# A graph network of four layers: edge loads cut at 112, 15 and 1 partitions, and a first node stage without GpSimd

**Profile.** The page is one execution under the profiler, slowest core; times in us unless marked ns, Lnnn a source line. Parts: engine busy times, 40 slices in busy tenths (PEclk is TensorE's granted clock), DMA queues, the critical chain, the costliest instruction groups (busy, mean ns, idle before and its releaser), DMA issues. The chain is left out here.

```text
span 4848.5 us, 77182 instructions
## 1 busy us (share of the span) xinstructions
PE 3264.2 (67%) x17572; PEld 2667.8 (55%) x17572; DVE 2991.6 (62%) x13412; ACT 2211.5 (46%) x4711; POOL 2819.5 (58%) x2373
## 2 busy tenths in 40 slices
PE   0433333356666377776999998889995566656699
PEld 0433333345555255554666666579994445545599
DVE  1666666667676488885665555556665555555477
ACT  0322222234333266765544444456663333333598
POOL 2577777768888422223777777600005777777543
PEclk9766666656556599998999999989997666666799
DMA  6444444446666655552667777667762333333587
GB/s 248 90 92 91 91 88 91 91 103 146 147 145 149 177 174 173 177 176 91 143 148 149 150 151 152 131 204 217 217 205 47 46 45 45 45 45 45 144 274 236
DMA packets 434315, 652.02 MB, mean 134 GB/s; under 512 B 68752, under 2 KB 223270, under 8 KB 432783
## 3 DMA queue, kind: packets, MB, share of 16 engines
q1 hardware_dynamic: 275966, 468.85, 29.5%
q0 software_dynamic: 156800, 154.58, 22.6%
q10 hardware_dynamic: 1296, 26.16, 1.3%
HBM read 364.71 MB, written 284.62 MB: 134 GB/s over the span
## 5 line engine op out<-in xcount | busy, mean ns | idle before, releaser
L652 POOL DMA_INDIRECT sums<-edges_total,edges_scatter_to x784 | 1240.6, 1582 | 292.8 <-issue 229.6
L637 POOL DMA_INDIRECT edges_rows<-x,edges_index x784 | 752.9, 960 | 785.8 <-DVE edges_index L666 548.4
L146 DVE BATCH_NORM_STATS2 edges_stats<-edges_rows 128x6 f32<-128x128 f32 x1176 | 267.2, 282 | 808.5 <-DMA edges_rows<-x,edges_index 554.4
L814 PE MATMUL edges_p_tail<-edges_msg,edges_equal 128*128 128x256 f32 (+1 forms) x1960 | 446.4, 402 | 296.7 <-DVE edges_equal L796 227.7
L196 ACT ACTIVATE edges_rows<-edges_rows,edges_shift,edges_rstd 128x128 f32<-128x128 f32 x1176 | 468.0, 480 | 330.6 <-DVE edges_shift L182 209.8
L814 PEld LDWEIGHTS edges_p_tail<-edges_msg,edges_equal 128*128 128x128 f32 x1960 | 391.3, 256 | 401.9 <-DVE edges_equal L796 287.6
L637 POOL DMA_INDIRECT edges_rows<-in_x,edges_index x392 | 375.0, 957 | 232.4 <-DVE edges_index L666 113.8
L814 PE MATMUL edges_p_tot<-edges_msg,edges_equal 128*128 128x129 f32 (+1 forms) x1960 | 410.6, 399 | 9.9 <-DVE edges_equal L796 6.3
L943 PE MATMUL edges_p_turned<-ident,edges_rows 128*128 128x128 f32 x196 | 54.1, 431 | 534.4 <-ACT edges_rows L196 534.4
L814 PEld LDWEIGHTS edges_p_tot<-edges_msg,edges_equal 128*128 128x128 f32 x1960 | 398.3, 312 | 21.1 <-issue 17.0
L1728 POOL TENSOR_TENSOR nodes_base<-nodes_x,c 128x512 f32<-128x512 f32 x98 | 124.5, 1271 | 464.4 <-DVE nodes_x L1783 464.4
(11 more groups left out here) (269 smaller groups left out, 8466.7 us busy)
## 6 DMA issues: line engine op xcount, KB each, us to landing
sums<-zeros SPq DMA_DIRECT2D x192, 264.0 KB
nodes_t<-sums SPq DMA_DIRECT2D x196, 258.0 KB, 2.8
x<-nodes_done SPq DMA_DIRECT2D x196, 256.0 KB, 2.9
nodes_x<-x SPq DMA_DIRECT2D x196, 256.0 KB, 3.1
nodes_t<-sums SPq DMA_DIRECT2D x98, 512.0 KB, 3.6
sums<-zeros ACTq DMA_DIRECT2D x9, 2838.0 KB, 41.9
sums<-zeros SPq DMA_DIRECT2D x192, 133.0 KB
sums<-zeros SPq DMA_DIRECT2D x192, 132.0 KB
```

What stands on the lines that cost most here:

```text
L146: ins = dve.bn_stats(stats[:, k, :], x)
L637: pool.indirect_dma_start(rows[:, b, j, :], None, of[:, :], bass.IndirectOffsetOnAxis(ap=index[:, b, j:j + 1], axis=0)).then_inc(s.gathere ...
L652: pool.indirect_dma_start(table[:, :], bass.IndirectOffsetOnAxis(ap=s.to[:, b, j:j + 1], axis=0), s.total[:, b, j, :], None, compute_op=AL ...
L814: ins = pe.matmul(to(j), pairs(s.equal[:, b % 2, :], k)[:, j * P:(j + 1) * P], messages(k), start=(k == j), stop=(k == J - 1))
```

**Timings so far.**

- time, median of 3 runs: 4848.71 us (4848.23 to 4850.59)
- the profiled execution: 4850.21 us, span 4848.5 us
- busy over the span: PE 67%, PEld 55%, DVE 62%, ACT 46%, POOL 58%
- 1750 to 2100 us (`nodes1`), busy: PE 268.85, DVE 286.38, ACT 246.72, POOL 74.98 of 350 us
- the same stretch: granted TensorE clock 0.93, DMA share 0.55, 177 GB/s

**Reference program.**

```python
x = x + elu(sum0 / rowsum)                          # end of layer 0
h = jnp.maximum(_layernorm(x, axis=-1), 0.0)        # (x - m) / sqrt(v + 1e-5)
pooled = segment_sum(msg, dst)                      # by the edge stage before
h = (1.0 + eps) * h + pooled
h = relu(_bn(h @ Wm1 + bm1, g1, b1, m1, v1)) @ Wm2 + bm2
x = x + _bn(h, g2, b2, m2, v2)                      # folded into Wm2 and the bias c2
```

**Modification.** The edge arrays are loaded as transfers of 112, 15 and 1 partitions instead of 127 and 1. In `nodes1` VectorE adds the bias c2 and GpSimd has no block. The roots are cut in three: VectorE makes the variances, ScalarE gives exp(-0.5 ln v) two turns behind the last group of the four, and VectorE refines it by one Newton step. VectorE's final sum runs one turn later and first in its turn; the store goes a turn later too.

```diff
+EVEN_P = FULL_P // 16 * 16
...
+def of_edges(to, of, width):
+
+
+    row = ET * width
+    parts = [(0, EVEN_P, row), (EVEN_P, FULL_P, row), (FULL_P, FULL_P + 1, REST * width)]
+    return [(to[lo:hi, 0:n], of[lo * row:lo * row + (hi - lo) * n].rearrange("(p t) -> p t", t=n))
+            for lo, hi, n in parts]
...
-        first_loads += [(to[0:FULL_P, :], of[0:FULL_P * ET].rearrange("(p t) -> p t", t=ET)),
-                        (to[FULL_P:FULL_P + 1, 0:REST], of[FULL_P * ET:E].rearrange("(p t) -> p t", p=1))]
+        first_loads += of_edges(to, of, 1)
...
-    q.graph_loads = [
-        (g.ew[0:FULL_P, :], ew[0:FULL_P * ET].rearrange("(p t) -> p t", t=ET)),
-        (g.ew[FULL_P:FULL_P + 1, 0:REST], ew[FULL_P * ET:E].rearrange("(p t) -> p t", p=1)),
-        (g.ef[0:FULL_P, :], ef[0:FULL_P * ET, :].rearrange("(p t) d -> p (t d)", t=ET)),
-        (g.ef[FULL_P:FULL_P + 1, 0:REST * 16], ef[FULL_P * ET:E, :].rearrange("(p t) d -> p (t d)", p=1))]
+    q.graph_loads = of_edges(g.ew, ew, 1) + of_edges(g.ef, ef.rearrange("e d -> (e d)"), 16)
...
-                pipeline(sp, NODE_GROUPS, [(1, reload), (7, reload_t1), (9, store)], NR, loops)
+                pipeline(sp, NODE_GROUPS, [(1, reload), (7, reload_t1), (10, store)], NR, loops)
...
-            @block.gpsimd
-            def _(pool):
-                def add_bias(i, b):
-                    grp = NR * i + b
-                    pool.wait_ge(x1_ready, grp + 1)
-                    if later(i, b, NR):
-                        pool.wait_ge(out_ready, NR * (i - 1) + b + 1)
-                    pool.tensor_tensor(base[:, b, :, :], x1[:, b, :, :], g.c2[:, :, :], ALU.add).then_inc(base_ready, 1)
-
-                pipeline(pool, NODE_GROUPS, [(1, add_bias)], NR, loops)
...
+                def variances(i, b):
+
+                    found = quad(i, b)
+                    if found is None:
+                        return
+                    lo, n, batch, (v, m) = found
+                    d = diff[:, 0:n * J]
 
                     def of(k):
                         return stats[:, lo:lo + n, :, k].rearrange("p g j -> p (g j)")
-                    r, t = (w[:, lo:lo + n, :].rearrange("p g j -> p (g j)") for w in (rstd, shift))
                     dve.wait_ge(counted, NR * i + b + 1)
                     dve.memset(spot, 0.0)
-                    root_chain.begin()
+                    var_chain.begin()
+                    var_chain.done(dve.tensor_tensor(d, of(1), of(4), ALU.subtract))
+                    var_chain.done(dve.tensor_tensor(v, of(2), of(5), ALU.add))
+                    dve.tensor_tensor(m, of(1), of(4), ALU.add)
+                    var_chain.wait(dve, batch)
+                    var_chain.done(dve.scalar_tensor_tensor(out=d, in0=d, scalar=D / 4.0, in1=d, op0=ALU.mult,
+                                                            op1=ALU.mult))
+                    var_chain.wait(dve, batch)
+                    var_chain.done(dve.tensor_tensor(v, v, d, ALU.add))
+                    var_chain.wait(dve, batch)
+                    var_chain.end()
+                    dve.tensor_scalar(v, v, 1.0 / D, LN_EPS, ALU.mult, ALU.add).then_inc(var_ready, 1)
+
+                def roots(i, b):
+
+                    found = quad(i, b)
+                    if found is None:
+                        return
+                    lo, n, batch, (v, m) = found
+                    r, t = (w[:, lo:lo + n, :].rearrange("p g j -> p (g j)") for w in (rstd, shift))
+                    y, w = seed[:, 0:n * J], tmp[:, 0:n * J]
+                    dve.wait_ge(seeded, batch + 1)
                     if later(i, b, NR):
                         dve.wait_ge(normed, NR * (i - 1) + b + 1)
-                    root_chain.done(dve.tensor_tensor(diff[:, at], of(1), of(4), ALU.subtract))
-                    root_chain.done(dve.tensor_tensor(var[:, at], of(2), of(5), ALU.add))
-                    root_chain.done(dve.tensor_tensor(both[:, at], of(1), of(4), ALU.add))
+                    root_chain.begin()
+                    root_chain.done(dve.scalar_tensor_tensor(out=w, in0=y, scalar=-0.5, in1=v, op0=ALU.mult,
+                                                             op1=ALU.mult))
                     root_chain.wait(dve, batch)
-                    root_chain.done(dve.scalar_tensor_tensor(out=diff[:, at], in0=diff[:, at], scalar=D / 4.0,
-                                                             in1=diff[:, at], op0=ALU.mult, op1=ALU.mult))
+                    root_chain.done(dve.tensor_tensor(w, w, y, ALU.mult))
                     root_chain.wait(dve, batch)
-                    root_chain.done(dve.tensor_tensor(var[:, at], var[:, at], diff[:, at], ALU.add))
+                    root_chain.done(dve.scalar_tensor_tensor(out=r, in0=w, scalar=1.5, in1=y, op0=ALU.add,
+                                                             op1=ALU.mult))
                     root_chain.wait(dve, batch)
-                    root_chain.done(dve.tensor_scalar(var[:, at], var[:, at], 1.0 / D, LN_EPS, ALU.mult, ALU.add))
-                    root_chain.wait(dve, batch)
-                    for _ in rsqrt_in_steps(dve, batch, root_chain, var[:, at], r, tmp[:, at]):
-                        pass
-                    root_chain.wait(dve, batch)
-                    dve.scalar_tensor_tensor(out=t, in0=both[:, at], scalar=-0.5, in1=r, op0=ALU.mult,
+                    root_chain.end()
+                    dve.scalar_tensor_tensor(out=t, in0=m, scalar=-0.5, in1=r, op0=ALU.mult,
                                              op1=ALU.mult).then_inc(shift_ready, n)
-                    root_chain.end()
+
+                def add_bias(i, b):
+                    grp = NR * i + b
+                    dve.wait_ge(x1_ready, grp + 1)
+                    if later(i, b, NR):
+                        dve.wait_ge(out_ready, NR * (i - 1) + b + 1)
+                    dve.tensor_tensor(base[:, b, :, :], x1[:, b, :, :], g.c2[:, :, :], ALU.add).then_inc(base_ready, 1)
...
-                pipeline(dve, NODE_GROUPS, [(1 - QUAD, inverse_ahead), (0, inverse_last), (0, scale_sums), (6, mix),
-                                            (0, add_pos), (1, add_exp), (1, moment), (8, finish), (1, roots)],
+                pipeline(dve, NODE_GROUPS, [(1 - QUAD, inverse_ahead), (0, inverse_last), (9, finish), (0, scale_sums),
+                                            (6, mix), (0, add_pos), (2, roots), (1, add_exp), (1, moment),
+                                            (1, add_bias),
+                                            (1, variances)],
                          NR, loops)
...
-                act.preload_act_table_set("exp_and_others")
+                act.preload_act_table_set("natural_log_exp_and_others")
+
+                def seeds(i, b):
+
+
+                    last = isinstance(i, int) and NR * i + b == NODE_GROUPS - 1
+                    if b % QUAD != QUAD - 1 and not last:
+                        return
+                    half, n = b // QUAD, b % QUAD + 1
+                    batch = (NR // QUAD) * i + half
+                    act.wait_ge(var_ready, batch + 1)
+                    act.activation(log[:, 0:n * J], var[:, half, 0:n * J], ACT.Ln).then_inc(log_ready, 1)
+                    act.wait_ge(log_ready, batch + 1)
+                    if later(i, b, QUAD):
+                        act.wait_ge(root_steps, 3 * batch)
+                    act.activation(seed[:, 0:n * J], log[:, 0:n * J], ACT.Exp, scale=-0.5).then_inc(seeded, 1)
...
-                pipeline(act, NODE_GROUPS, [(7, hidden), (0, exps), (6, copy), (5, norm)], NR, loops)
+                pipeline(act, NODE_GROUPS, [(7, hidden), (2, seeds), (0, exps), (6, copy), (5, norm)], NR, loops)
```

More of the change, by code:

```diff
@@ L1657, in nodes1 @@
         diff = sb("mean_diff", [P, QUAD * J])
-        both = sb("mean_sum", [P, QUAD * J])
-        var = sb("var", [P, QUAD * J])
+        both = sb("mean_sum", [P, NR // QUAD, QUAD * J])
+        var = sb("var", [P, NR // QUAD, QUAD * J])
+        log = sb("log_var", [P, QUAD * J])
+        seed = sb("root_seed", [P, QUAD * J])
         tmp = sb("root_tmp", [P, QUAD * J])
@@ L1667, in nodes1 @@
         p_turned, p_map, p_out = ps("p_turned", 1), ps("p_map", 4), ps("p_out", 2)
-        (base_ready, inv_steps, u_ready, exp_ready, pos_ready, x1_ready, counted, root_steps, shift_ready, normed, mixed,
+        (base_ready, inv_steps, u_ready, exp_ready, pos_ready, x1_ready, counted, var_steps, var_ready, log_ready, seeded, root_steps,
+         shift_ready, normed, mixed,
          h_turned, h_copied, mapped, mid_ready, projected, out_ready) = (
@@ L1671, in nodes1 @@
                 "base_ready", "inv_steps", "u_ready", "exp_ready", "pos_ready", "x1_ready", "moments_counted",
-                "root_steps", "shift_ready", "normed", "mixed", "h_turned", "h_copied", "mapped", "mid_ready",
-                "projected", "out_ready"))
```

(23 more changed lines are left out.)

**Predicted.** VectorE was taken to pace the first node stage: 0.87 + 0.4 - 0.65 = 0.6 us a group, 60 us over 98, taken as 52. With 4 us at the start, 4848.7 - 52 - 4 = 4792 us, range 4772 to 4822.

**Effect.** New time over old: 0.9695, so faster.

The changed kernel took 4701.16 us in the median of 4 runs (4698.39 to 4705.51), against 4849.50 us before (now four runs): a ratio of 0.9695 with a 95% interval of 0.9678 to 0.9712, or 148 us less. The forecast was 4792 us, with a range down to 4772. The direction held, the size did not: 2.6 times the forecast 57 us were gained.

A forecast was written before the change was run, and what follows sets the result against it.

The forecast's parts named there:

- The start, forecast at 4 us: Edge-array loads at the start: with 112, 15 and 1 partitions issues shorten and the whole program starts some 4 us earlier.
- The idle time before VectorE's final sum: First node stage: with the final sum one turn later the projection is ready, freeing up to 0.87 us a group.
- 0.4 us a group: VectorE's chain of roots, first node stage: four of twelve steps stay, 1.9 us instead of 3.5, so 0.4 us less a group.
- The bias on VectorE: First node stage: the added 128x512 sum costs VectorE about 0.65 us a group; GpSimd's 1271 ns were off the path.
- The 8 us taken off for imperfect coupling: First node stage: 52 us taken instead of 60, since turns with roots will not couple perfectly.
- The risk that was named for the other side: ScalarE changes its table between logarithm and exponential, or its late seeds make VectorE wait: about 4865 us; slower given 0.05.

**Why the forecast was right in its direction and missed the size.**

The change gained 148 us where 57 were forecast, and at most 77. Three runs that each made one part of it gained 64 us (the load of the edge attributes cut at 112, 15 and 1 partitions), 8 us (the loads of src, dst and the edge weights cut so) and 76 us (the new node stage with the old loads), together 148.

- **The start, forecast at 4 us, gave 72. This is the step that failed, and it is 68 of the 91 us of the miss.** The forecast priced the loads by how long they held the queue ahead of the zeroing (5.41 us for dst). That much was sound: the zeroing of the sums starts 6 us earlier, and the small loads alone gave 8 us. It left out what the largest load does after it is issued. The main cause of the start's gain is that the load of the attributes, 1555.8 KB in one transfer of 127 partitions, ran on a single DMA engine: between 84 and 98 us the DMA share was 0.07 at 27 GB/s (one engine of sixteen is 0.0625), with every compute engine idle. The zeroing kept all engines busy until about 80 us, and the load was still draining long after. SyncE's next transfers stood behind it: one store took 49.31 us to issue and landed some 46 us later, and ScalarE's first norm, which overwrites what that store reads, began at 145.34 us. With this one load cut and all else as before, the kernel took 4786.01 us, 64 us less, and the first scatter moved from 169.6 to 103.8 us. The rows with the idle engines stood in the trace of the kernel before; they lie 50 us and more behind the loads that the change edits.
- **The idle time before VectorE's final sum, 0.87 us a group, did go (0.05 us remain), but not for the reason given.** The forecast had it freed by running the sum one turn later. That move alone gave 5 us; most of the idle time stayed, and what it freed came back in two small operations. The idle time was of two kinds. Every fourth turn it was about 2 us (2.10 in the turn that was read), because TensorE, idle for 3.91 us during VectorE's row of roots, came back at a granted clock of 0.50 and took 3.16 instead of 1.95 us for the projection. In the other turns it was 0.48 us, the plain wait for the projection.
- **The main cause of the node stage's gain is that the row of roots, 3.49 us on VectorE every fourth group, became two pieces of under 1 us, 1.7 us together.** With that alone, the bias still on GpSimd and the final sum where it was, the kernel took 4752.23 us, 97 us less than before, with the clock at 1.00 throughout. About 44 us of it is the shorter row and 50 us the idle time. The forecast had the first (0.4 us a group; it took a step as 0.215 us, by its rows it is 0.206 us, which leaves the 0.4 as it is) and did not connect the second to it. How much of the 50 us the cut gave and how much the shorter row stays open: no run cut the row at its old length. With the row left whole and 1.26 us shorter the kernel took 4795.16 us, 54 us less, and the slow projection stayed behind half of the rows.
- **The bias on VectorE was priced at 0.65 us a group; that was near its length, but its net cost is about 0.22 us.** It takes 0.59 us from its start to the next one's. The changed kernel with the old loads took 4774.21 us, the one with only the roots cut, so with the bias on GpSimd, 4752.23 us. The difference is less than the length because the bias fills a wait for the projection that the cut of the roots leaves: 0.36 us a group without it, 0.05 with it. The forecast had that wait go by itself. The bias on VectorE is a loss all the same, and these two runs say that GpSimd's 1271 ns off the path were the better place. They differ in the lag of the final sum as well, which alone gave 5 us on the kernel before; the bias by itself was not run with everything else equal, so its share of the 22 us is settled only to that size.
- **The 8 us taken off for imperfect coupling were not needed.** The terms gave 60 us for the node stage, and it gave 76. That they came so near is in part luck: the largest term, 0.87 us of idle time, was right in size and wrong in its cause.
- ScalarE did not change its table within the stage (one load, at its start) and its seeds came in time: VectorE had no wait on them, and the two added operations took 204 and 216 ns. The risk that was named for the other side was absent.

**What to carry to other kernels.**

Ask of every transfer how many DMA engines it is spread over, before asking when it is issued: cut it so that its bulk is spread, here 112 partitions (a multiple of 16), and leave the rest to small ones, here 15 and 1. A stretch with all compute engines idle and a DMA share near one sixteenth is the sign, and the victim is whatever stands behind in the same queue, here a store and not the load itself. In a pipeline that one engine paces, look for the turn that is longer than the others and for what TensorE's clock does right behind it: making one long row shorter and cutting it into pieces can return as much again as the instructions that it saves.

**What the runs showed of the hardware that was not expected.**

- Issuing is not a fixed cost. The same kind of store issue took 0.33 us in the median and 49.31 us with a one-engine transfer ahead of it in the queue; the one-engine load itself took 72.28 us to issue when the zeroing had begun first.
- Before the change TensorE's granted clock had fallen to 0.50 after 3.91 us without work and was back at 1.00 in the next turn (0.78 in 1916.4 to 1918.8 us, 1.00 in 1918.8 to 1923.0 us). The Trainium skill (TensorE: Matmul & The Clock Gate, "Part 1: The HAM clock gate (the "warmup" mystery)") names two states of this clock gate, 1.2 and 2.4 GHz; the stretches here with 0.50 and 1.00 agree. How long TensorE had been idle did not settle it alone: in the kernel with one Newton step, 2.59 to 2.66 us without work were followed by the projection of the full clock (1.95 us) in ten cases and by a slow one (2.85 to 3.30 us) in the ten others.
- One transfer of 15 partitions and one of 1 beside each bulk transfer cost little: the three parts of dst were issued in 1.08 us, where 127 and 1 partitions took 5.41 us.
